# Readout products of a state-space scan issued in fours instead of in pairs

## What was changed

A sum of a step is issued three steps after the last step of its four (it was: of its pair), and one wait for the fourth product stands ahead of each four (it was: a wait for the second product ahead of each pair). `G` is 4. The numbers of products, their operands and their column groups stay as they are.

```diff
 def sum_slots():
     slots = {}
     for c in range(UNITS * P_DIM):
-        last = c // 2 * 2 + 1
+        last = c // G * G + G - 1
         slots.setdefault(min(last + SUM_LAG, UNITS * P_DIM), []).append(c)
     return slots
...
-                if g % 2 == 0:
-                    pe.wait_ge(s_hc, c + 2)
+                if g == 0:
+                    pe.wait_ge(s_hc, c + G)
                 mm(y_ps[32 * g:32 * g + 32, :], ssum, hc[c % RH], start=False, stop=m == M - 1,
                    tile_position=(0, 32 * g)).then_inc(s_ysum, 1)
```

## The computation

```python
def step(h, t):
    xt, dtt, Bt, Ct = t
    dA = jnp.exp(dtt[..., None] * A)
    h = h * dA + dtt[..., None] * Bt[:, :, None, :] * xt[..., None]
    y = jnp.einsum('bhpn,bhn->bhp', h, Ct)
    return (h, y)
...
y = ys.transpose(1, 0, 2, 3).reshape(Bsz, L, DI_) + xi * D_skip
y = y * jax.nn.silu(z)
```

## Where the time went without the edit

| | before |
|---|---|
| median of 3 runs | 458.31 us (458.3 to 458.84) |
| profiled execution, its own time | 458.06 us |
| profiled execution, span | 456.3 us |
| VectorE (DVE) busy | 383.6 us, 84% |
| TensorE (PE) busy | 325.0 us, 71% |
| ScalarE (ACT) busy | 305.1 us, 67% |
| GpSimd (POOL) busy | 224.9 us, 49% |
| 250 to 280 us: PE, DVE, ACT, POOL busy | 24.80, 29.77, 22.91, 25.77 us |
| granted clock of PE, 250 to 280 us | 1.00 |
| granted clock of PE, 400 to 420 us and 420 us to the end | 0.78 and 0.92 |
| time on the chain that ended last | DVE 46%, ACT 17%, PE 15%, issue 15% |

### Profiler output for the unedited kernel

The page is one execution under the profiler, slowest core; times in us unless marked ns, Lnnn a source line. Parts: engine busy times, 40 slices in busy tenths (PEclk is TensorE's granted clock), DMA queues, the critical chain, the costliest instruction groups (busy, mean ns, idle before and its releaser), DMA issues.

```text
span 456.3 us, 3842 instructions
## 1 busy us (share of the span) xinstructions
PE 325.0 (71%) x929; PEld 89.4 (20%) x930; DVE 383.6 (84%) x515; ACT 305.1 (67%) x420; POOL 224.9 (49%) x183
## 2 busy tenths in 40 slices
PE   0978139974863987887859968558677767754874
PEld 0422113321211321211212212112111111210221
DVE  3999999999205659899999999889999997998554
ACT  1599926979679178696884958967749436426153
POOL 4000000000031139989798797877977945754510
PEclk9999659995975998999998999978998969886899
DMA  8100000000008202727327265183172271100001
GB/s 294 48 0 0 1 0 1 0 0 1 0 0 185 70 21 34 189 56 185 94 44 181 51 137 119 33 194 74 28 192 58 32 188 35 36 0 0 13 0 23
DMA packets 16502, 29.82 MB, mean 65 GB/s; under 512 B 3232, under 2 KB 3232, under 8 KB 16224
## 3 DMA queue, kind: packets, MB, share of 16 engines
q1 hardware_dynamic: 16480, 29.58, 26.8%
HBM read 3.88 MB, written 0.52 MB: 10 GB/s over the span
## 4 chain that ended last, share of the span: by engine, by line
DVE 46%; ACT 17%; PE 15%; issue 15%; DMA 3%; POOL 2%; SPq 1%; DVEq 1%; ACTq 0%; POOLq 0%
DVE turn L874 19%; PE bank L677 9%; DVE turn L893 5%; DVE turn L867 5%; PE bank L564 4%; DVE env L884 4%; DVE turn L901 3%; ACT bank L1084 3%; DMA ids_sb<-ids 2%; DVE tie L841 1%; DVE hot L840 1%; ACT L1005 1%; ACT env L1005 1%; DVE xd L879 1%; POOL env L1187 1%
## 5 line engine op out<-in xcount | busy, mean ns | idle before, releaser
L874 DVE TENSOR_TENSOR_SCAN turn<-bank,turn 128x512 f32<-128x512 f32 x128 | 154.4, 1207 | 8.7 <-ACT bank L1084 8.6
L1084 ACT ACTIVATE bank<-xd,neg_A 128x512 f32<-128x512 f32 x112 | 75.3, 684 | 61.1 <-DVE turn L874 60.9
L1187 POOL TENSOR_TENSOR env<-turn,env 128x512 f32<-128x512 f32 x64 | 81.1, 1273 | 24.3 <-DVE turn L874 20.5
L677 PE MATMUL bank<-env,amps 128*64 128x512 f32 x128 | 63.7, 658 | 29.0 <-DVE env L884 15.5
L867 DVE TENSOR_TENSOR turn<-bank,amps 128x512 f32<-128x512 f32 x96 | 63.5, 663 | 5.2 <-PE bank L647 3.7
L1187 POOL TENSOR_TENSOR turn<-turn,amps 128x512 f32<-128x512 f32 x32 | 40.6, 1270 | 39.7 <-DVE turn L874 36.8
L884 DVE TENSOR_TENSOR env<-env,turn 128x2048 f32<-128x2048 f32 x16 | 35.6, 2283 | 24.8 <-ACT turn L969 24.8
L1146 POOL TENSOR_TENSOR xn<-hot,first_split 64x512 f32<-64x512 f32 x4 | 5.0, 1256 | 97.3 <-ACT first_split L997 97.3
L665 PE MATMUL bank<-env,const_sb 128*32 128x512 f32 x128 | 35.0, 672 | 23.6 <-POOL env L1187 23.6
L1187 POOL TENSOR_TENSOR turn<-turn,env 128x512 f32<-128x512 f32 x32 | 41.8, 1323 | 16.5 <-DVE turn L874 11.9
L963 ACT ACTIVATE env<-xd,neg_half 128x512 f32<-128x512 f32 x64 | 40.4, 709 | 12.3 <-PE bank L677 12.1
(11 more groups left out here) (155 smaller groups left out, 478.8 us busy)
## 6 DMA issues: line engine op xcount, KB each, us to landing
xd<-turn SPq DMA_DIRECT2D x28, 256.0 KB, 4.7
amps<-turn SPq DMA_DIRECT2D x28, 256.0 KB, 5.0
env<-hid SPq DMA_DIRECT2D x96, 64.0 KB, 2.0
amps<-hid SPq DMA_DIRECT2D x32, 64.0 KB, 2.9
first_rest<-turn SPq DMA_DIRECT2D x8, 256.0 KB, 5.4
ids_sb<-ids SPq DMA_DIRECT2D x1, 1024.0 KB, 8.0
pos_sb<-pos SPq DMA_DIRECT2D x1, 1024.0 KB, 12.2
w_sb<-w SPq DMA_DIRECT2D x1, 750.0 KB, 9.9
```

The source lines that it names most:

```text
L677: last = mm(field_ps[b % 2][0:D, :], amps[:, j, s, :], env[:, j % RE, s, :], start=t == 0 and s == 0, stop=t == ST - 1 and s == SCALES - 1)
L874: v_.tensor_tensor_scan(state[c % RS], decay[c % RD][:, :], drive[c % RC], 0.0, ALU.mult, ALU.add).then_inc(s_state, 1)
L1084: act(decay[c % RD][:, :], dt_rep[k % RP], ACT.Exp, scale=neg_A[:, v // BATCH, p:p + 1]).then_inc(s_decay, 1)
L1187: tt(hc[c % RH], state[c % RS], c_rep[k % RW], ALU.mult).then_inc(s_hc, 1)
```

## Measured

Change in run time: +1.0%.

The kernel with the change took 462.71 us (median of 6 runs, 460.96 to 464.73) against 458.31 us (6 runs, 456.54 to 459.51): a ratio of 1.0103, with a 95% interval of 1.0062 to 1.0143. It is slower, by 4.4 us.

What follows compares the result with a forecast made beforehand. The prediction took VectorE to set the pace, with room on TensorE. It summed +0.1 us at the end and about 0 before to no change within 0.2%: 458.5 us, range 456.7 to 460.8 us.

Steps and rivals of the forecast that it cites:

- VectorE sets the pace and TensorE has room: From 250 to 280 us: VectorE works 29.77 of 30 us, TensorE about 25, so TensorE has room.
- Fours take about 1.1 us, and at most 32 us of TensorE's work goes: Sums on TensorE: at most 64 pairs of 1.05 us become 32 fours of about 1.1 us, some 32 us less.
- Moving only the first pair is worth about 0 before the end: Sums before the mixer's end: the second pair keeps place and wait, the first moves two steps later; about 0 us.
- Four in place of two add 0.1 us at the end: Mixer's end: the last four waits for the last product as the last pair did, adding about 0.1 us.
- The strongest way to slower: the clock, near 461 us: Before the last four: TensorE idles about 2.4 us, the lower clock follows, near 461 us; slower by over 0.2%: chance 0.31.

## Afterwards

### Why the prediction was wrong

The forecast was 458.5 us, no change, from 456.7 to 460.8 us; 462.71 us lies above it.

**The main cause of the measured outcome is work taken out of one gap of TensorE at the end of each unit: without it, products behind the gap run more often at the lower clock, and VectorE waits for them.** In that gap TensorE waits for ScalarE ahead of a later unit's projections, and the first pair of the unit's last four sums used to run there. The change moves it behind the projections. At the end of the second unit, idle time rose from 1.26 to 2.44 us and the projections from 1.95 us (granted clock 1.00) to 2.94 us (0.64); the last four and the gate (VectorE's read of the unit's 16 sums) come after them, and the gate, which had not waited, waited 0.90 us. With a pair's work put back ahead of the last four of each unit, 8 pairs in all, the kernel took 458.57 us, a ratio of 0.9994 (0.9958 to 1.0031) to the kernel before; with the work put back at the 24 other places and not there, 462.1 us, a ratio of 1.0080 (1.0039 to 1.0120). With the old waits alone put back and no work it took 462.96 us.

That the clock goes with the time is seen within one program too, whose order is fixed: of 24 executions of the kernel before, the eight shortest (up to 457.26 us) had mean granted clocks of 0.875 to 0.894, the eight longest (from 459.18 us) 0.870 to 0.884. Which of the two leads, these executions do not show by themselves. The gaps part the kernels more sharply. Six units end with such a gap, and eight kernels were profiled once each: before, with the change, and six variants of it. The projections ran slowly at two to five of the six gaps in the four kernels that took 461.15 us or more, and at none or one in the four that took 459.75 us or less; the gate waited behind every slow one, 18 in all, and behind none of the other 30. That the clock is the link is read from these traces; no run set the clock by itself.

Point by point:

- *VectorE sets the pace and TensorE has room.* Right for busy time: VectorE worked 29.77 of 30 us from 250 to 280 us. But room on TensorE was taken to be free, and here it is not: the room is idle time, and with more of it the granted clock fell from 0.891 to 0.845 in the profiled executions.
- *Fours take about 1.1 us, and at most 32 us of TensorE's work goes.* Right: a four takes 1.06 us, and the sums fell from 70.2 to 42.8 us. The Trainium skill, TensorEngine Tiling (Array Packing), Key Properties, says that different tiles can work in parallel; the trace agrees, by these 1.06 us against 1.05 us for a pair.
- *Moving only the first pair is worth about 0 before the end.* This is the step that failed: it was worth 3.5 to 4.4 us, since the time of the kernel before comes back (458.57 us against 462.71 us) when work stands again where the first pairs of the units' last fours stood, and does not (462.1 us) when it stands only where the other first pairs did. It was judged by the order and the waits, and by those it holds: with the fours in their new order and a pair's work back ahead of each of the 32 fours, the ratio is 1.0009 (0.9976 to 1.0042). What was not asked is in which gaps of TensorE the first pairs stood and what ran behind each gap. With the sums at their new places and the old waits by pairs, the kernel still took 461.15 us, 2.9 us above the kernel before: the place is most of it.
- *Four in place of two add 0.1 us at the end.* Too small: at the last gate the four took 1.94 us, and VectorE waited 3.57 us instead of 2.61 us, in the profiled executions. But it waited 3.41 and 3.55 us there too in the profiled executions of the two kernels whose medians came back, with a pair's work ahead of all fours and ahead of the last ones only, so this is not what sets the change apart from them.
- *The strongest way to slower: the clock, near 461 us.* The mechanism was right, and it was placed in one stretch only. The forecast let it act once, behind the pair taken from the end of the mixer, with 2.4 us of idle time; it did act there, after 4.09 us of idle time. It acts in the units before as well: in the profiled execution, the longest of six, VectorE's waits over the whole mixer grew for decays from 8.6 to 11.1 us, for a norm from 6.7 to 8.8 us, and at the gates from 3.3 to 5.4 us. The first two are not the whole account: they were 9.2 and 6.7 us alike with the work put back at the 8 places (458.57 us) and at the 24 others (462.1 us).

The wait for a decay shows how the clock reaches VectorE by way of ScalarE. In the kernel with the change, the timelines of TensorE, ScalarE and VectorE at the end of a convolution:

```profile
245.40 3.89 PE L564 MATMUL bank<-xn,diag 128*64 128x512 f32 x6
...
249.33 0.59 ACT L1034 ACTIVATE env<-bank 64x512 f32<-64x512 f32 x1 [4.86 <-PE bank L564]
...
250.53 1.22 DVE L874 TENSOR_TENSOR_SCAN turn<-bank,turn 128x512 f32<-128x512 f32 x1 [1.06 <-ACT bank L1084]
```

The products of the convolution took 3.08 us in the kernel before, and that scan did not wait. ScalarE, whose queue is in program order, waits 4.86 us for them (3.52 us before), makes the next decay late, and VectorE waits 1.06 us. Where the work was put back, at the 8 places or at the 24 others, that scan did not wait. With one profiled execution for each kernel, what share of the 4.4 us such waits hold, and what share the gates, stays open: the gates before the last waited 1.80 us in all with the change, and 1.92 us with the work back at the 8 places.

TensorE's clock in this case has the two levels of 2.4 and 1.2 GHz (1.00 and 0.50 of the granted clock), and the same four products take 1.06 us at one and 1.94 us at the other. The Trainium skill, TensorE: Matmul & The Clock Gate, What's actually happening, says that "the default state is throttled, and activity releases the throttle"; the runs agree, since giving TensorE a pair's more work for each four raised the granted clock from 0.845 to 0.877 and shortened the time.

### What to carry to other kernels

Work on an engine that is not the bottleneck may still earn its time: here a pair of small products kept TensorE busy ahead of products that something waits for. Before such work is removed or moved, look up in the timeline what stood in each gap of TensorE, and which products run behind the gap. A small product at the right place can do as much as many elsewhere: 8 pairs of work ahead of the last four of each unit gave back what 24 others did not. Which of the 8 matter most was not tried.

### What the runs showed of the hardware that was not expected

- More work made the kernel faster: with a pair of repeated products per four, TensorE had 332.2 us of busy time instead of 310.1 us, and the kernel took 459.4 us instead of 462.71 us.
- The mean granted clock does not tell the time. At 0.870 in the profiled execution, with a pair's work at the 24 other places, the kernel took 462.1 us; at 0.862, with it at the 8 places ahead of the last fours, 458.57 us; and at 0.917, with two pairs' work per four, 459.75 us. The placement of the same work counted for more than the mean clock; that it counts by which products meet the lower level is what the traces at the gaps suggest. Why two pairs' work, with the highest clock of all, ended 0.4% (0.02 to 0.75%) above the kernel before was not found.
- A longer idle time is not always followed by the lower level. With the change, two projections took 3.53 us after 2.04 us of idle time and 1.96 us after 3.73 us, in the same execution.
